# The second product of a small network moved off TensorE for three of its four steps

## The edit

For steps 1, 2 and 3 of the network (`SUMMED`), the second product is built from scaled rows: partition p holds the 8 hidden values gelu[128 b + p] in `gv`, and each engine multiplies the rows `d2_s[p, b, :]` by them and adds over b. VectorE takes b = 0 to 3 (`gs`), GpSimd b = 4 to 7 (`gp`), VectorE adds the two (`gt`). TensorE then sums over the partitions with a stationary 128x32 block of ones, four products of 64 columns into four strips (`sum`), and VectorE turns the strips and adds the earlier thought (`th`). `d2`, `trow` and `d2T` remain for step 0. The orders of all engines, the banks and the slots are new as well; eleven more copies out of PSUM are on ScalarE's list and as many fewer on VectorE's.

```diff
@@ -29,6 +29,7 @@
 STEPS = TILES * KV
 DC, HC = D // 128, HID // 128
 STRIP = 32
+SUMMED = (1, 2, 3)
 NORMS = 1 + K_STEPS
 EPS_X, EPS_N, EPS_R = 1e-5, 1e-6, 1e-6
 
@@ -47,68 +48,70 @@
 
 
 PE_ORDER = units("""
-    warm:0 warm:1 warm:2 warm:3 xT:1 warm:4 rep:0 warm:5 Ka:1 xT:2 K:1 Ka:2 K:2 mean:0 Q:0 var:0 Q:4 V:2 Q:5 aggm:0 kT:2
-    Q:1 mean:1 xT:0 V:1 var:1 T:4 K:0 d1:0 Q:7 Q:3 d2:0 T:1 G:1 d2T:0 Q:2 mean:2 kT:0 G:2 var:2 T:7 T:3 Q:6 kT:1 T:5
-    d1:1 S:3 S:4 d2:1 T:2 S:5 d2T:1 S:2 mean:3 T:6 S:1 var:3 T:0 S:6 X:3 S:0 d1:2 X:4 C:3 X:2 C:4 X:5 S:7 d2:2 O:4
-    d2T:2 C:5 mean:4 X:6 C:2 var:4 X:0 O:5 C:0 d1:3 X:7 X:1 O:0 C:7 d2:3 C:1 d2T:3 O:2 bc:0 O:1 C:6 O:3 O:6 O:7
+    warm:0 warm:1 warm:2 warm:3 xT:1 warm:4 rep:0 warm:5 Ka:1 xT:2 K:1 Ka:2 K:2 mean:0 Q:0 var:0 Q:4 V:1 Q:1
+    aggm:0 Q:5 mean:1 xT:0 V:2 var:1 K:0 kT:1 d1:0 T:0 Q:3 d2:0 T:4 d2T:0 Q:2 mean:2 T:5 kT:0 kT:2 var:2 T:1 S:0
+    d1:1 T:3 S:1 S:5 Q:6 S:4 Q:7 T:2 sum:1 G:2 mean:3 X:0 S:3 var:3 X:1 C:0 G:1 d1:2 X:4 T:6 C:1 S:2 O:0 C:4 S:6
+    sum:2 X:5 mean:4 O:1 var:4 T:7 C:5 X:2 d1:3 X:3 S:7 X:6 O:4 O:5 C:2 sum:3 C:6 X:7 C:3 bc:0 C:7 O:2 O:3 O:7
+    O:6
 """)
 
 ACT_ORDER = units("""
-    xTe:1 xTe:2 ksq:1 ksq:2 qsq:0 qsq:4 ve:2 qsq:5 kTe:2 qsq:1 ve:1 qTe:4 ve:0 ksq:0 gelu:0 qsq:7 qsq:3 trow:0
-    rows:0 qTe:1 gate:1 qsq:2 gate:2 qTe:3 qsq:6 qTe:5 gelu:1 trow:1 exp:3 exp:4 qTe:0 exp:2 exp:5 pTe:4 gelu:2
-    exp:6 trow:2 exp:0 exp:1 pTe:6 exp:7 cTe:0 pTe:7 gelu:3 cTe:7 trow:3 cTe:1 cTe:6 silu:1 silu:2
+    xTe:1 ksq:1 ksq:2 qsq:0 qsq:4 qsq:1 ve:1 qsq:5 xTe:0 ve:2 ve:0 ksq:0 gelu:0 kTe:1 qTe:0 trow:0 qsq:3 qTe:4
+    qsq:2 kTe:0 qTe:5 kTe:2 qTe:1 rows:0 gelu:1 exp:0 qTe:3 qsq:6 exp:1 qTe:2 exp:4 pTe:0 exp:5 pTe:1 qsq:7
+    gelu:2 cTe:0 qTe:6 cTe:1 pTe:4 exp:3 pTe:5 exp:2 exp:6 qTe:7 gelu:3 exp:7 pTe:3 gate:2 pTe:6 cTe:2 gate:1
+    cTe:6 pTe:7 cTe:3 cTe:7 silu:1 silu:2
 """)
 
 DVE_ORDER = units("""
-    stats:1 xn:1 stats:2 xn:2 wplus:0 cen:0 tab:0 tab:1 krot:2 fve:0 kcos:2 qrot:0 ft:0 kadd:2 qcos:0 aggv:0 qadd:0
-    qrot:4 stats:0 agg:0 qcos:4 krot:1 xn:0 qadd:4 qrot:5 xTe:0 cen:1 qcos:5 fve:1 qadd:5 kcos:1 ft:1 tab:2 kadd:1
-    qrot:1 zz:0 qcos:1 krot:0 qadd:1 kcos:0 kadd:0 qrot:7 qcos:7 qadd:7 qrot:3 th:0 qcos:3 gbias:1 qadd:3 cen:2
-    kTe:0 gbias:2 fve:2 qTe:7 qrot:2 qcos:2 ft:2 qadd:2 kTe:1 qrot:6 zz:1 qcos:6 msk:3 qadd:6 mx:3 msk:4 qTe:2 mx:4
-    th:1 msk:5 cen:3 rinv:3 qTe:6 msk:2 fve:3 mx:2 rinv:4 mx:5 ft:3 pTe:3 msk:0 rinv:2 msk:6 zz:2 rinv:5 mx:6 cTe:3
-    mx:0 pTe:2 cTe:4 pTe:5 msk:7 msk:1 mx:7 rinv:6 mx:1 th:2 rinv:0 norm:0 cen:4 rinv:1 cTe:5 cTe:2 fve:4 pTe:0
-    rinv:7 ft:4 zz:3 pTe:1 th:3 bcv:0 hb:0 gu:1 gu:2 gy:1 gy:2 gst:1 gst:2 gz:1 gz:2 gg:1 so:1 gg:2 so:2 fin:2
+    stats:1 xn:1 stats:2 xn:2 wplus:0 xTe:2 cen:0 tab:0 stats:0 fve:0 tab:1 ft:0 krot:1 tab:2 qrot:0 aggv:0 xn:0
+    qcos:0 kcos:1 agg:0 qadd:0 kadd:1 qrot:1 krot:2 cen:1 qrot:4 kcos:2 fve:1 qcos:1 kadd:2 ft:1 qcos:4 qrot:5
+    qadd:4 zz:0 krot:0 qadd:1 qcos:5 kcos:0 qadd:5 kadd:0 th:0 qrot:3 qcos:3 cen:2 qadd:3 fve:2 qrot:2 ft:2
+    qcos:2 msk:0 zz:1 qadd:2 mx:0 msk:1 gs:1 mx:1 rinv:0 gt:1 msk:4 msk:5 mx:4 th:1 rinv:1 mx:5 cen:3 qrot:6
+    fve:3 gbias:2 rinv:4 qcos:6 ft:3 qadd:6 msk:3 rinv:5 gbias:1 zz:2 qrot:7 mx:3 qcos:7 gs:2 qadd:7 gt:2 msk:2
+    rinv:3 th:2 mx:2 msk:6 cen:4 mx:6 rinv:2 fve:4 norm:2 ft:4 cTe:4 cTe:5 rinv:6 zz:3 pTe:2 msk:7 mx:7 gs:3
+    rinv:7 gt:3 norm:7 th:3 bcv:0 hb:0 gu:1 gu:2 gy:1 gst:1 gy:2 gst:2 gz:1 gz:2 gg:1 so:1 gg:2 fin:1 so:2 fin:2
 """)
 
 POOL_ORDER = units("""
-    lrs:1 lrs:2 kr:1 kr:2 root:0 rq:0 kmul:2 rq:4 qmul:0 lrs:0 rq:5 qmul:4 rq:1 root:1 qmul:5 kmul:1 kr:0 qmul:1
-    rq:7 kmul:0 qmul:7 rq:3 qmul:3 rq:2 root:2 qmul:2 rq:6 qmul:6 norm:3 root:3 norm:4 norm:2 norm:5 norm:6 norm:1
-    root:4 norm:7 grs:1 grs:2 fin:1
+    lrs:2 lrs:1 kr:1 root:0 kr:2 lrs:0 rq:0 rq:4 qmul:0 kmul:1 rq:1 root:1 rq:5 kmul:2 kr:0 qmul:4 qmul:1 qmul:5
+    kmul:0 rq:3 root:2 qmul:3 rq:2 gp:1 qmul:2 norm:0 norm:1 rq:6 root:3 norm:4 qmul:6 norm:5 gp:2 rq:7 qmul:7
+    norm:3 root:4 norm:6 gp:3 grs:1 grs:2
 """)
 
...
-K_SLOTS = [[2, 1], [0]]
-T_SLOTS = [[0], [4, 1, 3, 2], [5, 6], [7]]
-PROB_SLOTS = [[3, 5, 0], [4, 1], [2, 6, 7]]
-PT_SLOTS = [[3, 2, 0, 7], [4, 5, 6], [1]]
-CT_SLOTS = [[3], [4, 5, 0, 7], [2], [1, 6]]
+K_SLOTS = [[1, 0], [2]]
+T_SLOTS = [[0], [1, 7], [4, 3, 6], [5, 2]]
+PROB_SLOTS = [[1, 2], [4, 3, 7], [0, 5, 6]]
+PT_SLOTS = [[0, 4, 6], [1, 2, 7], [5, 3]]
+CT_SLOTS = [[0, 2], [4, 6], [1, 5, 3], [7]]
 
 
 def slot(table, i):
@@ -184,6 +187,10 @@
         f0 = sb("f0", [128, DC])
         ft = sb("ft", [128, DC])
         trow = sb("rows_out", [128, D])
+        gv = sb("gv", [128, K_STEPS, HC])
+        gs = sb("gs", [128, 2, D])
+        gp = sb("gp", [128, 4, D])
+        zs = sb("zs", [128, DC * STRIP])
         zt = sb("zt", [128, D])
         sums = sb("sums", [128, D])
         zz = sb("zz", [128, K_STEPS, HC])
@@ -249,8 +256,8 @@
         ac = {u: sem("act_" + u) for u in dict(ACT_ORDER)}
         dv = {u: sem("dve_" + u) for u in dict(DVE_ORDER)}
         po = {u: sem("pool_" + u) for u in dict(POOL_ORDER)}
-        dve_link, pool_link, dve_sq, dve_sc = (
-            sem(n) for n in ("dve_link", "pool_link", "dve_sq", "dve_sc"))
+        dve_link, pool_link, dve_sq, dve_sc, dve_gs = (
+            sem(n) for n in ("dve_link", "pool_link", "dve_sq", "dve_sc", "dve_part"))
 
         def after_pe(eng, kind, i):
             eng.wait_ge(pe[kind], place(PE_ORDER, kind, i))
@@ -591,6 +598,15 @@
                                                 hT[:, 2 * j + c:2 * j + c + 1].to_broadcast([128, STRIP]),
                                                 d2_s[:, 2 * j + c, :], start=(c == 0), stop=(c == 1))
                 last.then_inc(pe["d2"], 1)
+
+            def net_sum(k):
+
+                after_dve(eng, "gt", k)
+                for j in range(4):
+                    last = nc.tensor.matmul(NET[STRIP * j:STRIP * j + STRIP, 256:256 + DC * STRIP], ones[:, 0:STRIP],
+                                            gs[:, 0, :].rearrange("p (c j r) -> p j c r", j=4, r=STRIP)[:, j],
+                                            start=True, stop=True)
+                last.then_inc(pe["sum"], 1)
 
             def net_broadcast():
 
@@ -641,6 +657,8 @@
                     net_d2(i)
                 if kind == "d2T":
                     net_turn("d2T", i, trow, "trow")
+                if kind == "sum":
+                    net_sum(i)
                 if kind == "bc":
                     net_broadcast()
 
@@ -695,7 +713,10 @@
 
             def gelu(k):
                 after_dve(eng, "zz", k)
-                if k > 0:
+                if k in SUMMED:
+                    nc.scalar.activation(gv[:, k, :], zz[:, k], ACT.Gelu).then_inc(ac["gelu"], 1)
+                    return
+                if k > 0 and k - 1 not in SUMMED:
                     after_pe(eng, "d2", k - 1)
                 nc.scalar.activation(hT[:, :], zz[:, k], ACT.Gelu).then_inc(ac["gelu"], 1)
 
@@ -781,7 +802,20 @@
                 nc.gpsimd.tensor_tensor(p3, p3, rinv[:, s, :].unsqueeze(2).to_broadcast([128, 4, 128]),
                                         ALU.mult).then_inc(po["norm"], 1)
 
+            def weigh_upper(k):
+
+                after_act(eng, "gelu", k)
+                eng.wait_ge(l_d2, 16)
+                if k != SUMMED[0]:
+                    after_dve(eng, "gt", k - 1)
+                link(nc.gpsimd.tensor_tensor(gp[:, :, :], d2_s[:, 4:8, :], gv[:, k, 4:8].unsqueeze(2).to_broadcast([128, 4, D]),
+                                             ALU.mult))
+                link(nc.gpsimd.tensor_tensor(gp[:, 0:2, :], gp[:, 0:2, :], gp[:, 2:4, :], ALU.add))
+                nc.gpsimd.tensor_tensor(gp[:, 0, :], gp[:, 0, :], gp[:, 1, :], ALU.add).then_inc(po["gp"], 1)
+
             for kind, i in POOL_ORDER:
+                if kind == "gp":
+                    weigh_upper(i)
                 if kind == "lrs":
                     after_dve(eng, "stats", i)
                     rows_ = slice(0, 128 if i else 64)
@@ -961,7 +995,33 @@
                 eng.wait_ge(l_agg, 16)
                 two_rows(agg_s, f0).then_inc(dv["aggv"], 1)
 
+            def weigh(k):
+
+                after_act(eng, "gelu", k)
+                eng.wait_ge(l_d2, 16)
+                for b in range(2):
+                    nc.vector.tensor_tensor(gs[:, b, :], d2_s[:, b, :], gv[:, k, b:b + 1].to_broadcast([128, D]),
+                                            ALU.mult).then_inc(dve_gs, 1)
+                for b in range(2):
+                    eng.wait_ge(dve_gs, 4 * SUMMED.index(k) + b + 1)
+                    nc.vector.scalar_tensor_tensor(out=gs[:, b, :], in0=d2_s[:, 2 + b, :], scalar=gv[:, k, 2 + b:3 + b],
+                                                   in1=gs[:, b, :], op0=ALU.mult, op1=ALU.add).then_inc(dve_gs, 1)
+                eng.wait_ge(dve_gs, 4 * SUMMED.index(k) + 4)
```

(45 more changed lines are left out.)

## What the kernel has to compute

```python
xn = layernorm(x, 1e-5)                              # x: 2 x 1024 x 256, all float32
# attention: 16 heads, 4 key heads, head size 128, a window of 64 keys behind each token
q, k = rope(rms_norm(xn @ Wq.T)), rope(rms_norm(xn @ Wk.T));  v = xn @ Wv.T
s = softmax(q @ k.T / sqrt(128) + mask) @ v @ Wo.T   # Wo: 256 x 2048
# network: acts on the last token of each batch alone
thought = layer_norm(xn)[:, -1, :] @ agg_w + agg_b   # 256
for _ in range(4):
    t = layer_norm(thought)
    t = gelu(t @ d1_w + d1_b)                        # first product, 256 x 1024
    thought = thought + (t @ d2_w + d2_b)            # second product, 1024 x 256
b = thought @ bc_w + bc_b
g = silu(layer_norm(xn + sigmoid(xn @ gate_w + gate_b) * b))
out = x + s * g
```

## Where the time went without the edit

| | |
|---|---|
| time, median of 2 runs | 88.94 us (88.75 to 89.13) |
| the profiled execution's own time | 89.05 us |
| its span (slowest of 8 cores; the others 85.0 to 87.0) | 87.2 us |
| granted TensorE clock | 0.998 to 1.000 on every core |
| busy: TensorE products | 80.7 us, 93% |
| busy: VectorE | 63.9 us, 73% |
| busy: ScalarE | 46.6 us, 53% |
| busy: GpSimd | 41.3 us, 47% |
| first and last `d1` product begin | 26.5 and 67.9 us |
| waits of TensorE | 3.0 us in all, none of them after 20 us in the groups shown |
| chain that ended last | TensorE 63%, DMA 20%, queue of SyncE 11% |

### Its profile

One profiled execution on the slowest core, in us unless ns is written; L12 is line 12 of the kernel. 1 busy time (PEld: TensorE's weight loads), 2 busy tenths in 40 slices (PEclk: granted clock), 3 DMA queues, 4 the chain that ended last, 5 costly groups with the idle time before them and its releaser, 6 DMA issues.

```text
span 87.2 us, 1641 instructions; the slowest of 8 cores (85.0 to 87.2 us)
## 1 busy us (share of the span) xinstructions
PE 80.7 (93%) x488; PEld 56.3 (65%) x488; DVE 63.9 (73%) x161; ACT 46.6 (53%) x189; POOL 41.3 (47%) x72
## 2 busy tenths in 40 slices
PE   5979999999996799999999999999999999999950
PEld 5865355454541336585688996887897776888830
DVE  1235049999999979899999999999891410577960
ACT  2311555754457659454707999899991555102300
POOL 4054175999994659784644183800465000004230
PEclk9999999999999999999999999999999999999999
DMA  1989899999999999930000000000000000000003
GB/s 23 182 199 158 226 317 421 378 334 242 214 348 225 276 250 341 281 100 19 0 8 0 0 0 0 0 8 0 4 0 0 0 0 0 0 11 0 0 14 107
DMA packets 4059, 10.21 MB, mean 117 GB/s; under 512 B 593, under 2 KB 1682, under 8 KB 3794
## 3 DMA queue, kind: packets, MB, share of 16 engines
q1 hardware_dynamic: 4048, 10.11, 41.4%
q10 hardware_dynamic: 2, 0.00, 0.0%
HBM read 9.45 MB, written 0.26 MB: 111 GB/s over the span
## 4 chain that ended last, share of the span: by engine, by line
PE 63%; DMA 20%; SPq 11%; issue 1%; DVE 1%
DMA Wq<-wq 20%; PE bank L533 16%; PE bank L397 10%; PE bank L497 8%; PE bank L522 8%; PE bank L505 5%; PE net L590 5%; PE bank L481 4%; PE net L573 3%; SPq L367 2%; PE net L580 1%; SPq L364 1%; PE bank L470 1%; SPq L368 1%; SPq L369 1%
## 5 line engine op out<-in xcount | busy, mean ns | idle before, releaser
L397 PE MATMUL bank<-Wq,xT 128*128 128x512 f32 x32 | 15.1, 600 | 1.4 <-DMA Wq<-wq 1.4
L657 ACT ACTIVATE junk<-bank 128x128 bf16<-128x128 f32 (+1 forms) x44 | 11.5, 276 | 8.0 <-PE bank L397 6.9
L533 PE MATMUL bank<-Wo,cT 128*128 128x256 f32 x64 | 14.9, 381 | 0.0
L533 PEld LDWEIGHTS bank<-Wo,cT 128*128 128x128 f32 x64 | 11.8, 190 | 1.9 <-issue 0.4
L781 POOL TENSOR_TENSOR prob<-prob,rinv 128x512 f32<-128x512 f32 x7 | 7.3, 1040 | 10.7 <-DVE rinv L1033 10.4
L677 ACT ACTIVATE prob<-bank,nb 128x128 f32<-128x128 f32 x32 | 11.3, 375 | 0.1
L770 POOL TENSOR_TENSOR t<-t,rq 128x512 f32<-128x512 f32 x8 | 8.3, 1038 | 4.9 <-DVE t L903 4.8
L397 PEld LDWEIGHTS bank<-Wq,xT 128*128 128x128 f32 x32 | 5.5, 190 | 6.7 <-issue 6.7
L657 ACT ACTIVATION_READ_ACCUMULATOR junk<-bank 128x1 f32 (+1 forms) x44 | 9.1, 206 | 0.0
L737 POOL TENSOR_TENSOR rq<-sse,neghalf 128x4 f32<-128x4 f32 x8 | 8.3, 1038 | 0.6
L497 PE MATMUL bank<-kTb,qT 128*128 128x128 f32 x64 | 8.4, 277 | 0.0
(11 more groups left out here) (123 smaller groups left out, 162.9 us busy)
## 6 DMA issues: line engine op xcount, KB each, us to landing
Wq<-wq SPq DMA_DIRECT2D x4, 512.0 KB, 12.0
Wo<-wo SPq DMA_DIRECT2D x4, 512.0 KB, 21.5
d_s<-d1w SPq DMA_DIRECT2D x1, 1024.0 KB, 10.3
d_s<-d2w SPq DMA_DIRECT2D x1, 1024.0 KB, 13.0
Wk<-wk SPq DMA_DIRECT2D x2, 256.0 KB, 4.5
Wv<-wv SPq DMA_DIRECT2D x1, 512.0 KB, 8.1
rows_s<-rows SPq DMA_DIRECT2D x1, 512.0 KB, 19.9
Vb<-Va SPq DMA_DIRECT2D x3, 128.0 KB, 15.8
```

The source lines that it names most:

```text
L397: last = nc.tensor.matmul(dst, xT[:, n, c, :], w[:, c, :], start=(c == 0), stop=(c == DC - 1))
L533: last = nc.tensor.matmul(projected(n), cT[:, slot(CT_SLOTS, s), 128 * h:128 * h + 128], Wo[:, G * j + h, :], start=(s == first_of(n) and ...
L657: last = nc.scalar.activation(junk[rows_, at % 2, 128 * h:128 * h + 128], bank_of(of, i)[rows_, 128 * h:128 * h + 128], ACT.Square, accum_ ...
```

## On the chip

Change in run time: +5.3%.

The changed kernel takes 94.00 us (median of 11 runs, 93.14 to 97.95) against 89.82 us for the kernel before, measured beside it (median of 10 runs, 88.75 to 91.57). The ratio is 1.053, with a 95% interval of 1.046 to 1.060: the kernel is 5% slower. This ratio and the later ones are taken from undisturbed runs alone, so they can differ a little from the ratio of the two medians.

A forecast was written before the change was run, and what follows sets the result against it. The prediction took TensorE as the bound: 4.4 us removed less 1.1 us of added sums, about 3.3 us net, would give 85.6 us; with about a third of the gain lost to waits and tail, 86.5 us, range 85.0 to 89.3.

The forecast's parts named there:

- TensorE's work falls by 3.3 us: On TensorE, second product and turning of its row removed for three of four steps, 4.4 us, less 1.1 us of sums.
- the sums: On TensorE, three added partition sums of four 64-column products, estimated at 0.3 to 0.4 us each, 1.1 us in all.
- The passes on VectorE cost 0.42 and 0.49 us each, 2.7 us a step, and its total stays: On VectorE, four weighted passes and two adds per step, some 8 us added, offset by 7.5 us of copies moved away.
- eleven copies: Copies of about 0.68 us each moved from VectorE to ScalarE, 7.5 us taken off VectorE.
- GpSimd takes 3.8 us a step, 11 in all: On GpSimd, passes over 1024, 512 and 256 elements per step, its busy time rising by some 11 us from 41.
- ScalarE's: ScalarE's busy total, claimed to grow by about 5 us.
- From the activation to the new thought a step grows from 2.2 to 5.2 us, 9 us in all, and mostly hides: Latency added in the network's chain over three steps; about a third of the gain lost to TensorE waits and tail.
- New orders give it other work to hide behind: New engine orders let the 9 us of added chain latency hide behind other work, except about a third of the gain.
- The way to the other side: VectorE and GpSimd, in strict order, delay queries and probabilities; TensorE dry 5 to 6 us, about 91 us; slower: 0.13.

## Looking back

### Why the prediction was wrong

The forecast was 86.5 us, 3% faster, within 85.0 to 89.3; the kernel takes 94.0 us and is 5.3% slower (4.6% to 6.0%).

**The main cause** is that VectorE's weighing passes (rows of the second product's weights times hidden values) and GpSimd's run over SBUF at the same time, and that a pass of VectorE makes no progress while one of GpSimd that began before it is under way. VectorE's passes of 256 elements took 1.11 and 0.84 us; with GpSimd given powers on 128x4 in place of its passes, about as long in all, they took 0.41 and 0.48 us, and the median span fell from 90.0 to 85.7 us (this kernel leaves out half the product). With the whole product on VectorE, whose passes then take 0.41 and 0.48 us throughout, the kernel took 1.008 of the time before, against 1.053. VectorE, already busy for 9.8 to 10 us of every 10 between 40 and 60 us, lost 6.4 us (11.2 us of passes against 4.8), and TensorE, which had never paused between 40 and 80 us, stood idle there for 4.7 us. The time lost on VectorE is not the whole of it: with the whole product on it alone it was as busy from 40 to 80 us (37.5 us), and TensorE stood idle for 2.1 us.

Point by point:

- *TensorE's work falls by 3.3 us.* Near: it fell by 2.8 us, from 80.7 to 77.9; the sums cost 1.0 us in all, the estimate was 1.1.
- *The passes on VectorE cost 0.42 and 0.49 us each, 2.7 us a step, and its total stays.* This is the step that failed. The passes took 1.11 and 0.84 us each, the three steps 13.7 us together in place of 8, and VectorE's total grew by 8.7 us. The durations were taken from rows where GpSimd wasn't streaming. Less was saved than forecast, too: with the new orders kept and the second product back on TensorE, VectorE's total fell by 2.6 us and not by the 7.5 that eleven copies were to give, so it would have grown by some 5 us even without the overlap (an estimate: 8 less 2.6). The trace of before had a stretched pass in the same view, in a row that the forecast passed over: one pass of the same shape with two SBUF operands,

```profile
L955 DVE TENSOR_TENSOR sums<-agg_s,f 128x256 f32<-128x256 f32 x1 | 0.9, 882 | 0.0
```

and its timeline shows GpSimd beside it:

```profile
16.63 1.04 POOL L763 TENSOR_TENSOR kt<-kt,kr 128x512 f32<-128x512 f32 x1
...
17.07 0.88 DVE L955 TENSOR_TENSOR sums<-agg_s,f 128x256 f32<-128x256 f32 x1
```

GpSimd's pass ends at 17.67, VectorE's at 17.95, again 0.28 us later. On core 2 of the same execution it began at 16.61, after GpSimd's pass had ended at 16.58, and took 0.42 us.

- *GpSimd takes 3.8 us a step, 11 in all.* Right: 4.0 us a step, and its busy time grew by 10.6 us. ScalarE's was forecast to grow by about 5 us and grew by 4.5.
- *From the activation to the new thought a step grows from 2.2 to 5.2 us, 9 us in all, and mostly hides.* Both lengths were too short, the growth was near: in the kernel before the three steps took 4.2, 5.0 and 3.6 us, in the changed one 9.3, 7.3 and 6.8 us, 10.7 us more in all. The wait was not for GpSimd's last pass, which in the step from 57.6 to 64.9 us was over 1.1 us before VectorE's own sum. The length by itself isn't what costs most: with the whole product on VectorE the three took 7.9, 6.8 and 6.4 us, and the kernel 1.008 of the time before. Where an engine does wait in this chain it is dear: with GpSimd begun after VectorE, VectorE waited 10.6 us for it and the ratio was 1.141.
- *New orders give it other work to hide behind.* With the second product back on TensorE and the new orders kept, the kernel took 1.016 (1.011 to 1.020) of the time before. They are no gain in themselves.
- *The way to the other side*, VectorE and GpSimd holding back the attention so that TensorE runs dry by 5 to 6 us, 91 us: this is what happened from 40 to 80 us (4.7 us more idle time). Over the whole span of the slowest core it was 7.0 us more, and the time 94.0 us. It was given 13%; what would bring it about, each weighing pass held up by one of GpSimd, stood in no price of the forecast.

The rest of the loss. Medians of the spans over all executions, each against the kernel before in the same session: the kernel with only VectorE's half lies 1.8 us below it (83.9 against 85.7), with powers on GpSimd added 0.1 below (86.0 against 86.1), with all eight parts on VectorE 0.1 above (86.2 against 86.1). GpSimd's time alone thus adds about 1.7 us and four more parts on VectorE about 1.9. If both simply add up, the changed kernel should lie at about 88.2 us (an estimate: 86.4 - 1.8 + 1.7 + 1.9); two of its cores, with a clock of 1.000, have 88.5. The other six lie at 89.7 to 91.4. On three of them the mean granted clock is 0.98, and it is seen to fall after a stretch with much idle time. Windows of core 3 (us, sum, busy PE, PEld, DVE, ACT, POOL, granted clock, DMA, GB/s):

```profile
44.00:48.00 4.00, 2.26 (x18) 1.29 (x16) 3.93 (x11) 2.30 (x11) 1.26 (x2) 1.00 0.00 0
48.00:52.00 4.00, 3.93 (x21) 3.93 (x22) 2.60 (x12) 3.20 (x17) 2.55 (x4) 0.57 0.00 0
```

TensorE is busy for 2.26 of 4 us and is then granted 0.57, near the lower level of 1.2 GHz, for the next 4. A mean of 0.98 over 90 us is 1.8 us of full-speed work lost, if TensorE is the limit meanwhile. In the profiled execution of the kernel before no core was under 0.998. The slowest core of the profiled execution had the full clock, but got a small table from memory at 13.0 us where the others had it by 10 to 12. For the last two (89.9 and 90.1 us, clock 0.995 and 0.997) no reason was found. How much of the 5.3% is the clock, how much such starts and how much something else was not measured apart.

Whether TensorE's relief is worth anything in time is shown only in part. With half of the product left out the kernel is 2% faster than before when VectorE does four parts unhindered (0.980), and 1% when GpSimd does four (0.990). With the whole product, no kernel here was faster than before: the best is that with all eight parts on VectorE, at 1.008 (1.003 to 1.013).

### What to carry to other kernels

Before work is split between VectorE and GpSimd, look whether both would read SBUF with two operands at the same time; if so, price VectorE's passes by a row in which GpSimd streams beside it, not by the cheapest row of that shape. Here half of the weighing took VectorE longer beside GpSimd (11.2 us) than the whole done alone (9.6 us). When a row of one shape shows two durations on one engine, 0.42 and 0.88 us, find out what ran beside the longer one before using either; and when relief of one engine is paid with the second busiest, look at the stretches, since totals (73% here) hide that it is full where it matters.

### What the runs showed of the hardware that was not expected

- On the eight cores of the changed kernel 79 of VectorE's 96 weighing passes took over 0.52 us, and each of these ended 0.28 to 0.29 us after a pass of GpSimd; where GpSimd had no streaming share beside them (all eight parts on VectorE, its half alone, powers on GpSimd, GpSimd after VectorE) none took over 0.49 us. Instructions of VectorE with an operand in PSUM kept their 0.68 us beside the same passes. GpSimd's own three passes grew by 0.06 us at most by the medians, but a pass of it that began just after one of VectorE grew by more: a pass for the attention's queries took up to 1.22 us in place of 1.04.
- Passes of 128x2 and 128x8 elements are held as well. In the kernel with the new orders alone, 48 of the 96 executions of three small SBUF operations of the network on VectorE (`ft`, `th`, `zz`; eight cores) took over 0.3 us, where 0.16 to 0.22 is usual, and 47 of these ended within 0.03 us of the end of a streaming pass of GpSimd.
- The powers of GpSimd on 128x4 elements, 1.01 us each, read and write SBUF too and held up nothing (VectorE's longest weighing passes beside them took 0.42 us, and 0.48 with a multiply and an add). By the Trainium skill, page "SBUF — State Buffer", section "SBUF: two separate sides", an instruction of GpSimd keeps the pair of SBUF ports that it shares with VectorE for its whole length. By that rule passes beside the powers would have been delayed as well; here the measurement differs, and what such an instruction holds seems to go with the data that it moves, which these runs don't settle.
- A wait put in to avoid the overlap cost 14% in place of 5%: with GpSimd begun after VectorE, each joining add waited 3.5 us on average, TensorE was busy for only a third of one stretch of 4 us, and the granted clock then stood at 0.56 to 0.58 for 8 us on the slowest core.
